# Edge pass of a graph kernel: more PSUM banks for the sums, adds made later, longer gaps around the TensorE steps, longer rings

### Which function is being tuned?

```python
# 1. "gat": 4 heads, self loops added
logits = leaky_relu(a_src[src] + a_dst[dst], 0.2)
alpha = segment_softmax(logits, dst, n)
x1 = segment_sum(h[src] * alpha[:, :, None], dst, n)
# 2. "attn": 1 head
logits2 = einsum('ec,ec->e', q[d2], k[s2]) * scale
out = segment_sum(v[s2] * segment_softmax(logits2, d2, n)[:, None], d2, n)
# 3. "typed": 8 heads, attention vectors by edge type, edge weights
alpha = sum(xs_j * att_src[etype]) + sum(xd_i * att_dst[etype]); alpha = where(alpha >= 0, alpha, 0.2 * alpha)
a = exp(alpha - segment_max(alpha, dst)[dst]); a = a / denom[dst] * ew[:, None]
out = segment_sum(xs_j * a[:, :, None], dst, n)
```

### What was edited?

The sums rotate through 6 (gat), 4 (attn) or 5 (typed) PSUM banks (before 4, 3, 4). Adds come 3 (gat, attn) or 2 (typed) slots after the sum (before 1). The batch chain starts earlier (attn: dots 34 visits ahead, before 28), and each step that follows a TensorE step stands 4 to 6 slots behind the step before it (before 1 to 3). There are 8 one-hot buffers (before 4), two logit and two edge-scale buffers, 6 table buffers (before 5). The rings hold 64, 44 and 64 visits (before 48, 40 and 48). Expansions of gat and typed run four to a slot behind the sum (before two to a slot ahead of it). The block numbers are loaded into registers of VectorE 4 at a time (before 16 at a time).

```diff
-ARENA = 10400
+ARENA = 11440
...
-        self.masked_at = {"gat": 2, "attn": 4, "typed": 3}[name]
+        self.masked_at = 15 + G - DOT_AHEAD if self.dot else -7
+        self.sum_banks = {"gat": 6, "attn": 4, "typed": 5}[name]
+        self.add_after = 2 if self.typed else 3
...
-DOT_AHEAD = 28
+DOT_AHEAD = 34
+SCALE_AHEAD = 3
 VISIT_END = NBATCH * G
-LEAD = 2 * G
+FIRST_SLOT = -4 * G
 QUARTER = 4
-TB = 5
+TB = 6
+OB = 8
+
+def batch_at(slot, offset):
+    k, left = divmod(slot - offset, G)
+    return k + 1 if left == 0 and 0 <= k + 1 < NBATCH else None
...
-    SB = 3 if ph.dot else 4
-    exp_banks = (3, 4, 5)
+    SB = ph.sum_banks
+    spread_bank = SB
+    logit_at = 0 if ph.dot else per_bank * 3 * K
+    logit_ps = ps[0:R, 7 if ph.dot else 6, logit_at:logit_at + P]
+    max_at = P if ph.dot else 0
+    max_ps = ps[:, 7, max_at:max_at + R]
+    grow_ps = ps[:, 7, max_at + R:max_at + R + H]
+    def logit(k):
+        return m.logit[:, k % 2, 0:R]
+    def dot_ps(v):
+        return ps[:, SB + v % 3, 0:K]
+    def spread_ps(g):
+        return ps[:, spread_bank + g // per_bank, (g % per_bank) * 3 * K:(g % per_bank + 1) * 3 * K]
...
             def onehot(v):
                 k, g = divmod(v, G)
                 act.wait_ge(S["distance"], v + 1)
-                if v >= 4:
-                    act.wait_ge(S["summed"], v - 3)
+                if v >= OB:
+                    act.wait_ge(S["summed"], v + 1 - OB)
...
-            weigh_at = G - 1 if ph.dot else G - 2
+            weigh_at = G - 1 if ph.dot else ph.masked_at + 20
...
             def turn_max(k):
                 pe.wait_ge(S["maxes"], k + 1)
-                nc.tensor.transpose(max_ps, m.seg_max[0:R, :], m.ident[0:R, 0:R]).then_inc(S["max_turned"], 1)
-                pe.wait_ge(S["growth"], k + 1)
                 if k:
                     pe.wait_ge(S["shrink"], k)
+                pe.wait_ge(S["growth"], k + 1)
                 nc.tensor.matmul(grow_ps, m.ones[0:R, :], m.growth[0:R, 0:H], start=True, stop=True).then_inc(S["grown"], 1)
+                nc.tensor.transpose(max_ps, m.seg_max[0:R, :], m.ident[0:R, 0:R]).then_inc(S["max_turned"], 1)
-            for v in range(-2 * LEAD, VISIT_END):
+            for v in range(FIRST_SLOT, VISIT_END):
                 if ph.dot:
-                    u = v + DOT_AHEAD + 1
+                    u = v + DOT_AHEAD + 2
...
-                else:
-                    k, g = (v + 2 * G) // G, v % G
-                    if 0 <= k < NBATCH and 4 <= g < 12:
-                        u = k * G + 2 * (g - 4)
-                        if g % 2 == 0:
-                            blks = block_of(u, 4)
-                        for i in range(2):
-                            expand(u + i, blks[(u + i) % 4])
                 if v >= 0:
...
-                    nc.tensor.matmul(sum_ps(v), m.onehot[:, v % 4, :], X[:, v % RING, 0:ph.WS], start=True, stop=True).then_inc(S["summed"], 1)
-                k, g = batch_at(v)
+                    nc.tensor.matmul(sum_ps(v), m.onehot[:, v % OB, :], X[:, v % RING, 0:ph.WS], start=True, stop=True).then_inc(S["summed"], 1)
+                if not ph.dot:
+                    for i in range(4):
+                        k = batch_at(v, i - 14)
+                        if k is not None:
+                            blks = block_of(k * G + 4 * i, 4)
+                            for j in range(4):
+                                expand(k * G + 4 * i + j, blks[j])
+                k = batch_at(v, ph.masked_at + 2)
                 if k is not None:
-                    if g == ph.masked_at + 2:
-                        turn_logits(k)
-                    if g == ph.masked_at + 9:
-                        turn_max(k)
+                    turn_logits(k)
+                k = batch_at(v, ph.masked_at + (12 if ph.dot else 13))
+                if k is not None:
+                    turn_max(k)
...
-                       "attn": [(c - 1, 1, masked)],
+                       "attn": [(c, 1, masked)],
...
-                (c + 3, 0, scan_ahead), (c + 3, 1, scan_back), (c + 4, 0, ends), (c + 4, 1, turn_ends), (c + 5, 0, run_scans), (c + 5, 1, from_others),
-                (c + 6, 0, join), (c + 6, 1, carry), (c + 7, 0, turn_joined), (c + 7, 1, join_first), (c + 8, 0, join_last),
-                (c + 10, 0, shift)]
+            joining = [(c + 6, 0, scan_ahead), (c + 6, 1, scan_back), (c + 7, 0, ends), (c + 7, 1, turn_ends)]
+            if ph.dot:
+                joining += [(c + 8, 0, run_scans), (c + 8, 0, from_others), (c + 8, 1, join), (c + 8, 1, carry),
+                            (c + 9, 0, turn_joined), (c + 9, 1, join_first), (c + 10, 0, join_last), (c + 16, 0, shift)]
+            else:
+                joining += [(c + 8, 0, run_scans), (c + 8, 1, from_others), (c + 9, 0, join), (c + 9, 1, carry),
+                            (c + 10, 0, turn_joined), (c + 10, 1, join_first), (c + 11, 0, join_last), (c + 17, 0, shift)]
...
-                if v >= 1:
-                    add(v - 1, blks[(v - 1) % G])
+                u = v - L
+                if u >= 0:
+                    if u % 4 == 0:
+                        blks = block_of(u, 4)
+                    if u % G == 0:
+                        rescale(u // G, blks[0])
+                    add(u, blks[u % 4])
...
-        edge_pass(nc, m, dram, Phase(m, "gat", H0, dram.t0, W0, W0, H0, 48))
+        edge_pass(nc, m, dram, Phase(m, "gat", H0, dram.t0, W0, W0, H0, 64))
...
-        edge_pass(nc, m, dram, Phase(m, "attn", 1, dram.t1, W1, WQ, WQ, 40))
+        edge_pass(nc, m, dram, Phase(m, "attn", 1, dram.t1, W1, WQ, WQ, 44))
...
-        edge_pass(nc, m, dram, Phase(m, "typed", H2, dram.t2, W2, WA, 2 * H2, 48))
+        edge_pass(nc, m, dram, Phase(m, "typed", H2, dram.t2, W2, WA, 2 * H2, 64))
```

### What did one profiled run look like?

How to read it: one execution, slowest core, us unless ns; L and a number is a source line. 1 busy time by engine, 2 the same in 40 slices (tenths; PEclk the granted TensorE clock), 3 DMA queues, 4 the chain that set the end, 5 groups by cost and what they waited for, 6 DMA issues and landing times. The chain is left out here.

```text
span 4962.2 us, 74006 instructions
## 1 busy us (share of the span) xinstructions
PE 3346.6 (67%) x13766; PEld 2197.6 (44%) x13766; DVE 3241.0 (65%) x11427; ACT 2269.2 (46%) x6293; POOL 2910.7 (59%) x3158
## 2 busy tenths in 40 slices
PE   0536676667676657777777777836666666665998
PEld 0424444444443434444444444524444434343887
DVE  4546666666667945665665566847777777776666
ACT  0225555445553335555555555524555545553332
POOL 1266666666662456666666662366666666661676
PEclk9966666666658978888988888956666777767999
DMA  6345444544442333444444443544444444442221
GB/s 54 107 136 146 140 141 140 148 142 140 141 140 68 111 105 111 114 114 113 113 116 115 113 112 103 190 133 134 130 132 132 136 131 131 133 132 54 63 68 49
DMA packets 313472, 586.81 MB, mean 118 GB/s; under 512 B 106395, under 2 KB 204231, under 8 KB 313111
## 3 DMA queue, kind: packets, MB, share of 16 engines
q0 software_dynamic: 122944, 354.78, 26.4%
q1 hardware_dynamic: 147832, 188.48, 13.7%
q10 hardware_dynamic: 42336, 39.66, 2.3%
HBM read 504.91 MB, written 77.73 MB: 117 GB/s over the span
## 5 line engine op out<-in xcount | busy, mean ns | idle before, releaser
L561 PE MATMUL psum<-big,onehot 128*128 128x264 f32 (+2 forms) x4992 | 2162.8, 549 | 846.7 <-DVE big L733 306.0
L561 PEld LDWEIGHTS psum<-big,onehot 128*128 128x128 f32 x4992 | 1064.5, 254 | 1240.7 <-issue 689.7
L755 DVE TENSOR_TENSOR acc<-acc,psum 128x264 f32 (+2 forms) x2496 | 1053.4, 422 | 596.1 <-PE psum L561 346.7
L446 POOL DMA_INDIRECT big<-table_attn,tables x832 | 787.7, 947 | 499.2 <-issue 186.2
L446 POOL DMA_INDIRECT big<-table_gat,tables x832 | 841.9, 1012 | 404.2 <-issue 211.3
L446 POOL DMA_INDIRECT big<-table_typed,tables x832 | 813.5, 978 | 432.9 <-issue 205.0
L472 ACT ACTIVATE dist<-iota,tables 128x128 f32<-128x128 f32 x2496 | 1000.0, 401 | 101.0 <-DMA tables<-edge_tables 14.2
L484 ACT ACTIVATE onehot<-dist,ones 128x128 f32<-128x128 f32 x1664 | 649.5, 391 | 862.7 <-PE psum L561 525.9
L518 PE MATMUL psum<-big,onehot_t 128*128 x2496 | 487.5, 309 | 233.4 <-issue 142.0
L597 DVE CUSTOM_DVE_ANT_0 junk<-psum,big 128x258 f32<-128x258 f32 x832 | 344.6, 415 | 333.3 <-DMA joins<-visit_joins 189.5
L481 ACT ACTIVATE onehot<-dist,weight,neg_weight 128x128 f32<-128x128 f32 x832 | 400.5, 482 | 327.5 <-PE psum L561 165.7
(11 more groups left out here) (251 smaller groups left out, 3630.8 us busy)
## 6 DMA issues: line engine op xcount, KB each, us to landing
onehot_t<-onehots SPq DMA_DIRECT2D x104, 512.0 KB
big<-visit_positions SPq DMA_DIRECT2D x52, 512.0 KB
onehots<-onehot_t SPq DMA_DIRECT2D x52, 512.0 KB
seg<-visit_segments SPq DMA_DIRECT2D x676, 24.1 KB
big<-table_gat,tables POOLq DMA_INDIRECT x832
big<-table_attn,tables POOLq DMA_INDIRECT x832
big<-table_typed,tables POOLq DMA_INDIRECT x832
big<-in_x_dram SPq DMA_DIRECT2D x98, 128.0 KB
```

What stands on the lines that cost most here:

```text
L446: pool.indirect_dma_start(X[:, v % RING, :], None, ph.table, bass.IndirectOffsetOnAxis(ap=column(k, 0)[:, g:g + 1].bitcast(I32), axis=0)). ...
L561: nc.tensor.matmul(sum_ps(v), m.onehot[:, v % 4, :], X[:, v % RING, 0:ph.WS], start=True, stop=True).then_inc(S["summed"], 1)
L755: nc.vector.tensor_tensor(row, row, sum_ps(v), ALU.add).then_inc(S["added"], 1)
```

### How long did it take before?

| | before |
|---|---|
| time, median of 3 runs | 4967.55 us |
| the profiled execution: time / span | 4963.85 us / 4962.2 us |
| busy: PE, DVE, ACT, POOL | 67%, 65%, 46%, 59% |
| granted TensorE clock, mean | 0.785 |
| gathers of gat, first to last start | 252.5 to 1485.1 us |
| gathers of attn, first to last start | 1732.3 to 3003.2 us |
| gathers of typed, first to last start | 3235.1 to 4464.2 us |

### What did the forecast say?

The prediction took GpSimd's gathers as the bound, 3190 us for three edge passes against 3733 us, a floor 540 us below today. It expected 60% back, some 325 us, giving 4640 us, range 4460 to 4810.

### Faster or slower?

New time over old: 1.0056, so slower.

The kernel after takes 4997.82 us (median of 9 runs, 4985.2 to 5004.97); the kernel before took 4968.74 us in the same comparison (10 runs, 4962.93 to 4975.92). The ratio is 1.0056 [1.0046, 1.0067]: 0.56% slower. The forecast was 4640 us. The profiled execution of after took 5011.02 us.

The account below looks back on a forecast made before the run.

Parts of the forecast that it names:

- The change removes most of these waits: Edge passes: more banks and one-hots let TensorE, ScalarE and VectorE drift apart by 4 to 8 visits, removing most mutual waits.
- The wait that I named: Typed window: VectorE waits 102.8 us for sums, read as engines in fixed order waiting for each other.
- What is left is GpSimd: Edge passes: GpSimd's 1.25 us a visit remains, 3120 us for three passes, 3190 with contention.
- 60% of 540 us: Edge passes: share expected back of the 540 us between today and GpSimd's floor, some 325 us.
- The gains of 110, 115 and 100 us: Expected savings in gat, typed and attn; attn's ring leaves only 10 visits between a gather's permission and its dot.
- The longer rings let gathers run ahead through a stall: Edge passes: longer rings keep gathers going through a stall, part of removing the waits; no separate size given.
- VectorE is close behind: Edge passes: VectorE nearly as limiting as GpSimd, with all its batch work and register loads four times a batch.
- The way to slower: Four 0.7 us register loads a batch, attn's tighter ring: 156 batches lose 1 us each, near 5120 us; slower 0.07.

### Why was the prediction wrong?

**The main cause.** In the edge passes, while GpSimd issues its stream of indirect gathers, the semaphore increments of the other engines, TensorE's above all, come up to several microseconds after the recorded end of the work. The change enlarges the distances between the steps in the engines' programs; that does not make an increment come sooner, so the pace hardly moved: a pass of gathers lasts 1226, 1274 and 1229 us in the new kernel, 1233, 1271 and 1229 in the kernel before. What little it won it lost at the opening of the passes, and the whole went from 4968.74 to 4997.82 us.

Four measurements show it. Beside gathers, 5% of TensorE's increments that can be paired with their instruction come over 7.9 us late in the first pass of the new kernel; in stages without gathers they take 13 to 15 ns. With plain row loads of the same size from SyncE in place of the gathers the new kernel took 3676 us and all increments came after 14 ns. With 640 gathers a pass of 16-byte rows put back, which nobody reads or waits for, it took 6038 us, with 9 to 14 us a visit while they ran and about 1 us as soon as they ended. And the lateness grows with the length of the unbroken stream: in the new kernel 55% of the increments that are due within 2.5 us of a stop of GpSimd are over 0.1 us late, and 97% of those due more than 10 us after one; in a version in which GpSimd waits after every eighth gather it is 7% and 97%.

The Trainium skill ("Perfetto Trace Analysis", section "Per-instruction lifecycle: what the profiler-reported window actually captures") says that TensorE's reported end is an estimate from the instruction's size, and that the semaphore update is pushed when PSUM acknowledges the write and then has to propagate. The traces agree that a finished instruction and a released wait are two events; how far apart they are, 13 to 15 ns without gathers and microseconds beside them, is this case's measurement. The Trainium skill ("SBUF — State Buffer", section "Who interferes with whom") has as its single rule that only the port pair shared by VectorE and GpSimd causes contention. No run here shows what happens at a port; but what was measured is of another kind than that rule foresees: VectorE's instructions are hardly slower beside gathers (in the typed pass an add took 441 ns, a scaling of rows 415; with plain row loads 437 and 413), while TensorE's increments come late.

**"The change removes most of these waits."** This is the step that failed. The prediction read the idle time ahead of adds, one-hots and gathers as engines in fixed order waiting for sums not yet done. By their recorded ends the sums were done; their increments were late. (Of the 273.7 us ahead of the gathers it also left out the 46.5 us that the profile charges to a DMA, and 1271 us are 24.4 us a batch, not 24.5; nothing hangs on either.) The wait that I named did go: what VectorE's adds wait for sums in 800 us of the typed pass fell from 102.8 to 16.4 us. But VectorE's idle time in that window is 222.4 us before and after. The largest wait moved to the first step of the batch's logits, which starts 22 to 24 ns after an increment of TensorE that is itself 2.4 to 8.7 us late. An add came a median of 3.1, 2.7 and 3.1 us after its sum before, and comes 6.6, 4.3 and 4.7 us after it now. Much of that is the greater distance itself: with plain row loads and prompt increments it is 1.4, 1.1 and 2.1 us in the kernel before and 4.1, 1.6 and 4.2 in the new one.

**"What is left is GpSimd", at 1.25 us a visit.** The two durations were right, 0.95 and 0.30 us. As a floor that the other engines could approach, with 60% of 540 us to be had (no row stood behind the 60%, and no run shows that contention is what makes a gather 978 ns in the mean), it was wrong, because the engines do not run freely beside an unbroken stream. In one stop of the first pass TensorE had ended its last sum at 1000.28 us; GpSimd gathered on until 1003.10, when its ring was full by what it had been told, and at 1004.64 to 1004.79 late increments of TensorE came in a bunch, the oldest 7.4 us late, and the other engines went on. Such stops are part of the 1.46 to 1.51 us a visit. Of the gathers' idle time in the window, 95.4 us were charged to sums before, and 90.5 us still are. The gains of 110, 115 and 100 us set down for gat, typed and attn came out, by the time from first to last gather, at 6.5, -0.3 and -2.7 us.

**"The longer rings let gathers run ahead through a stall."** The longer ring made the stall longer. A pass opens with a fill of the whole ring, gather upon gather; with 64 instead of 48 visits the fill lasts 80 instead of 60 us. In the first pass of the new kernel an increment of the first batch's chain came 43.3 us after the recorded end of its instruction and 3 us after the fill had ended; in the kernel before the same one was 26.8 us late. By the 64th add the new kernel is 19.7, 13.4 and 22.6 us behind in the three passes; from there to the last add it wins 11.4, 10.1 and 9.4 us, about 1%. That the gathers end no sooner and more visits are left to sum behind the last one (57.0 and 60.4 us to the last add instead of 42.1 and 47.5, in the two passes with 64 visits) is the late opening seen from the other end. With these two rings back at 48, and all else changed, the 64th add comes when it did before in both, and the ratio to the kernel before is 1.0011 [1.0001, 1.0021] instead of 1.0056 [1.0046, 1.0067]. I had not counted the fill at all. The third pass has 44 visits instead of 40 and its dot products 34 instead of 28 visits ahead; which of the two made its 13.4 us was not separated.

**"VectorE is close behind."** It is the limit only without gathers: beside them it is busy for 577.6 of 800 us, with plain row loads for 785.7 of 800 us in the first pass, 1 us a visit. The change is then worth 58 us (3733.8 to 3676.05 us, one execution each), so its idea works where increments arrive promptly, at a fifth of the gain that I forecast.

**The way to slower.** I saw it in register loads four times a batch and in attn's tighter ring. Neither sets the time: in the window the idle time ahead of the rescaling fell from 23.0 to 8.0 us, what stands ahead of the adds as register loads rose from 4.8 to 12.8, and attn's gathers take 1273.6 us instead of 1270.9. The slowdown came from the other two passes' rings, which I had counted as a gain.

**What stays open.** By what path the gathers hold up the increments, no run shows; nor whether TensorE's completion or only its increment is late, since its end is modelled. VectorE's ends are not, and its increments too can be late beside gathers (5% by over 1.6 and 2.5 us of those that could be paired, in the first and third pass of the new kernel; within 13 ns with plain row loads). With the plain loads the granted TensorE clock also rose from 0.790 to 0.927, so not all of the 1300 us between the two is the gathers' direct cost. And why the two kernels have so nearly the same total of stops was not derived.

### To carry to other kernels

Before you widen the distance between two engines, compare the recorded end of the producer with the moment at which its increment arrived: if the gap is nanoseconds in one stage and microseconds in another, more buffers will not close it, and what runs only in the slow stage is the suspect. A long unbroken stream of indirect gathers on GpSimd beside engines that wait for each other's semaphores can cost them most of the time for which it runs: three stretches of 870 us of gathers that nobody needed made this program 2362 us longer. Here plain loads from SyncE in its place were worth testing, as an experiment, before anything else. And a longer ring is not free: its first fill is a longer unbroken stream, paid for once per pass at the opening.

### What did the runs show of the hardware?

- A gather of 128 rows takes GpSimd 0.95 us and 0.30 us to the next whether a row has over 1000 bytes or 16, and its effect on the other engines does not need the bytes: 4 MB of gathered 16-byte rows cost 2362 us.
- TensorE's increments arrive 13 to 15 ns after the recorded end in stages without gathers. Beside gathers 5% of those that could be paired come over 7.9 us after it in the first pass of the new kernel, and over 11.1 us where the ring waited for adds; one at the opening of a pass came 43.3 us after it.
- The share of late increments goes with the time since GpSimd's last stop: with a pause after every eighth gather 7% within 2.5 us of it and 97% beyond 10 us.
- VectorE's increments can be late too, but less: 12 ns in the median; 95% within 0.01, 0.01 and 0.3 us by pass in the kernel before, and within 1.6, 0.01 and 2.5 us in the new one.
- With plain loads of 130 to 144 KB a visit from SyncE in place of the gathers, the same engines work through a visit in 0.92 to 1.06 us, with VectorE busy for 87% of the whole program.
